# Rounding every third piece of the feed-forward weights by two compares, on GpSimd and VectorE, in a fused Mamba and BitNet layer

## The diff under test

Pieces "q" with j % 3 == 1 (32 of 96) are rounded in another way. GpSimd compares 2w with the mean and writes 0 or 1 in bf16 into one of two new buffers `big`; VectorE, one step later, compares w with minus half the mean and subtracts: (w < -mean/2) - (2w > mean), which is minus the rounded weight, as fp8. ScalarE leaves these pieces out. For the other pieces ScalarE's sign gets scale -1 and bias +1.5 * 2^23, so that all stored weights are negated, and the factors by which gate, up and down products are scaled are negated as well (new columns 6 to 8 of `swbc`; 9 to 11 hold minus half the mean). The number of buffers of the ring `hC`, RHC, goes from 5 to 3. The helper `by_sign(j)` is true for the pieces that ScalarE does not round.

```diff
--- before.py
+++ after.py
@@ -123,7 +123,7 @@
     OL = [3, 3, 4, 4, 7, 7, 8, 8, 10, 10, 14, 14, 17, 18, 19, 19]
     LO = [2, 19]
     AHEAD = 2
-    RDA, RH, RHC, RD, RT = 6, 3, 5, 2, 2
+    RDA, RH, RHC, RD, RT = 6, 3, 3, 2, 2
     RU, RS, RG, RUN, RW = 20, 26, 22, 6, 8
 
     mstk = ExitStack()
@@ -150,6 +150,7 @@
     Cball = salloc(mstk, "Cball", [128, RUN * 1024], BF16)
     Cbc = [Cball[:, i * 1024:(i + 1) * 1024] for i in range(RUN)]
     esp = salloc(mstk, "esp", [128, 2 * CH], F32)
+    big = [salloc(mstk, "big%d" % i, [128, 1024], BF16) for i in range(2)]
     delta_t = [salloc(mstk, "delta_t%d" % i, [128, 2 * CH], BF16) for i in range(RD)]
     du_t = [salloc(mstk, "du_t%d" % i, [128, 2 * CH], BF16) for i in range(2)]
     duT = [salloc(mstk, "duT%d" % i, [128, 2 * CH], BF16) for i in range(RT)]
@@ -165,8 +166,8 @@
     xrel = [salloc(mstk, "xrel%d" % i, [128, 512], F32) for i in range(2)]
     smt = [salloc(mstk, "smt%d" % i, [128, 512], F32) for i in range(3)]
     acc = salloc(mstk, "acc", [128, 96], F32)
-    swrow = salloc(mstk, "swrow", [1, 112], F32)
-    swbc = salloc(mstk, "swbc", [128, 6], F32)
+    swrow = salloc(mstk, "swrow", [1, 116], F32)
+    swbc = salloc(mstk, "swbc", [128, 12], F32)
 
     wpf = ([guT[:, i * 2048:(i + 1) * 2048].bitcast(F32) for i in range(3)]
            + [gu[i // 2][:, i % 2 * 2048:(i % 2 + 1) * 2048].bitcast(F32) for i in range(4)])
@@ -281,6 +282,10 @@
     def on_act(j):
 
         return j % 8 in (0, 3, 5)
+
+    def by_sign(j):
+
+        return j % 3 == 1
 
     def wsrc(j):
 
@@ -435,6 +440,7 @@
     ve_scan = sem("ve_scan")
     ve_gate = sem("ve_gate")
     ve_sw = sem("ve_sw")
+    ve_sign = sem("ve_sign")
     ve_cmb = sem("ve_cmb")
     ve_gmx = sem("ve_gmx")
     ve_fq = sem("ve_fq")
@@ -462,7 +468,7 @@
             return po_wo, j + 1
         if kind == "a":
             return (ac_abs if on_act(j) else ve_abs), len([i for i in range(j + 1) if on_act(i) == on_act(j)])
-        return ac_sign, j + 1
+        return (ve_sign if by_sign(j) else ac_sign), len([i for i in range(j + 1) if by_sign(i) == by_sign(j)])
 
     def landed(pc):
 
@@ -793,8 +799,8 @@
                     t.matmul(ps[0:1, 0:96], ones1[:], acc[:], start=True, stop=True).then_inc(pe_tile, 1)
                 if k == K_WS2:
                     ps = bank(("ws", 2))
-                    t.wait_ge(ve_sw, 6)
-                    t.matmul(ps[:, 0:6], onesr[:], swrow[0:1, 102:108], start=True, stop=True).then_inc(pe_tile, 1)
+                    t.wait_ge(ve_sw, 8)
+                    t.matmul(ps[:, 0:12], onesr[:], swrow[0:1, 102:114], start=True, stop=True).then_inc(pe_tile, 1)
                 if k in gt_at:
                     g, i = gt_at[k]
                     ps = bank(("gt", (g, i)))[:].bitcast(FP16)
@@ -989,7 +995,7 @@
                     s.activation(xq16[:], xt[i % 2][:], AF.Identity, bias=csts[:, 3:4],
                                  scale=lst[i % 2][:, 20:21]).then_inc(ac_xq, 1)
                 for kind, j in piece_at.get(k - 1, []):
-                    if kind != "q":
+                    if kind != "q" or by_sign(j):
                         continue
                     if j == 0:
                         s.wait_ge(wo_out[0], 16 * 16)
@@ -998,7 +1004,7 @@
                         s.wait_ge(wq_out[j % 4], 16 * (j // 4))
                     s.wait_ge(po_prep, j + 1)
                     s.activation(wp8[j % 4].bitcast(FP8), wpf[buf_of[kind, j]], AF.Sign, bias=csts[:, 2:3],
-                                 scale=1.0, saturate=False).then_inc(ac_sign, 1)
+                                 scale=-1.0, saturate=False).then_inc(ac_sign, 1)
                 for kind, j in piece_at.get(k, []):
                     w = wpf[buf_of[kind, j]]
                     if kind == "a" and on_act(j):
@@ -1025,7 +1031,7 @@
 
             v.memset(csts[:, 0:1], 1e-5).then_inc(ev_cst, 1)
             v.memset(csts[:, 1:2], 1.0).then_inc(ev_cst, 1)
-            v.memset(csts[:, 2:3], -M32).then_inc(ev_cst, 1)
+            v.memset(csts[:, 2:3], M32).then_inc(ev_cst, 1)
             v.memset(csts[:, 3:4], M16).then_inc(ev_cst, 1)
             v.memset(onesr[:], 1.0).then_inc(ev_cst, 1)
             v.memset(ones1[:], 1.0)
@@ -1123,9 +1129,11 @@
                     v.tensor_single_scalar(swrow[0:1, 102:105], swrow[0:1, 99:102], 1e-5, ALU.max).then_inc(ve_sw, 1)
                     v.wait_ge(ve_sw, 5)
                     v.reciprocal(swrow[0:1, 105:108], swrow[0:1, 102:105]).then_inc(ve_sw, 1)
+                    v.tensor_scalar_mul(swrow[0:1, 108:111], swrow[0:1, 102:105], -1.0).then_inc(ve_sw, 1)
+                    v.tensor_scalar_mul(swrow[0:1, 111:114], swrow[0:1, 102:105], -0.5).then_inc(ve_sw, 1)
                 if k == K_WS2 + 1:
                     ps, free = tile(("ws", 2))
-                    v.tensor_copy(swbc[:], ps[:, 0:6]).then_inc(free, 1)
+                    v.tensor_copy(swbc[:], ps[:, 0:12]).then_inc(free, 1)
                 if starts_group(k + 1) is not None:
                     g = starts_group(k + 1)
                     if g == 0:
@@ -1136,7 +1144,7 @@
                     v.wait_ge(ve_sx, 2 * g + 2)
                     for i in range(4):
                         v.tensor_single_scalar(fst[:, 36 + i:37 + i], invsx[:, 2 * g + i % 2:2 * g + i % 2 + 1],
-                                               swbc[:, i // 2:i // 2 + 1], ALU.mult).then_inc(ve_cmb, 1)
+                                               swbc[:, 6 + i // 2:7 + i // 2], ALU.mult).then_inc(ve_cmb, 1)
                 if k - 1 in gu_at and gu_at[k - 1][2] == 1:
                     g, f, _, m = gu_at[k - 1]
                     ps, free = tile(("gu", (g, f, 1, m)))
@@ -1154,6 +1162,15 @@
                     sl = gu[m][:, f * 512:(f + 1) * 512]
                     v.scalar_tensor_tensor(sl, ps[:], fst[:, 38 + m:39 + m], gsb[m][:], ALU.mult,
                                            ALU.mult).then_inc(free, 1)
+                for kind, j in piece_at.get(k - 1, []):
+                    if kind == "q" and by_sign(j):
+                        half = wsrc(j)[0] + 9
+                        v.wait_ge(po_prep, j + 1)
+                        if j >= 4:
+                            v.wait_ge(wq_out[j % 4], 16 * (j // 4))
+                        v.scalar_tensor_tensor(wp8[j % 4].bitcast(FP8), wpf[buf_of[kind, j]], swbc[:, half:half + 1],
+                                               big[j // 3 % 2][:], ALU.is_lt, ALU.subtract,
+                                               saturate=False).then_inc(ve_sign, 1)
                 for kind, j in piece_at.get(k, []):
                     w = wpf[buf_of[kind, j]]
                     if kind == "a" and not on_act(j):
@@ -1245,7 +1262,7 @@
                     if g >= 1:
                         v.wait_ge(*evicted(("dn", (g - 1, 1, 1))))
                     for m in range(2):
-                        v.tensor_scalar(fst[:, 42 + m:43 + m], fst[:, 18 + m:19 + m], swbc[:, 2:3], 1.0 / 127.0,
+                        v.tensor_scalar(fst[:, 42 + m:43 + m], fst[:, 18 + m:19 + m], swbc[:, 8:9], 1.0 / 127.0,
                                         ALU.mult, ALU.mult).then_inc(ve_fq, 1)
 
         @block.gpsimd
@@ -1296,7 +1313,14 @@
                         g_.wait_ge(*landed((kind, j)))
                         if j == 0:
                             g_.wait_ge(*evicted(("ws", 2)))
-                        g_.tensor_scalar(w, w, swbc[:, 3 + mat:4 + mat], M32, ALU.mult, ALU.add).then_inc(po_prep, 1)
+                        if by_sign(j):
+                            if j >= 7:
+                                g_.wait_ge(*used((kind, j - 6)))
+                            g_.tensor_scalar(big[j // 3 % 2][:], w, 2.0, swbc[:, mat:mat + 1], ALU.mult,
+                                             ALU.is_gt).then_inc(po_prep, 1)
+                        else:
+                            g_.tensor_scalar(w, w, swbc[:, 3 + mat:4 + mat], M32, ALU.mult,
+                                             ALU.add).then_inc(po_prep, 1)
                 if 0 <= k < NSLOT:
                     u = k // 64 * 4 + k % 4
                     g_.wait_ge(ve_scan, 2 * k + 2)
```

## What the kernel has to compute

```python
x  = L0_attn_x                                  # (4, 4096, 1024)
xn = _layernorm(x)

def _weight_quant(w):
    scale = 1.0 / jnp.clip(jnp.mean(jnp.abs(w)), 1e-05)
    return jnp.clip(jnp.round(w * scale), -1.0, 1.0) / scale
def _act_quant(x):
    scale = 127.0 / jnp.clip(jnp.max(jnp.abs(x), axis=-1, keepdims=True), 1e-05)
    return jnp.clip(jnp.round(x * scale), -128.0, 127.0) / scale
def _bitlinear(x, w):
    return jnp.einsum('bsi,oi->bso', _act_quant(x), _weight_quant(w))

ffn = _bitlinear(silu(_bitlinear(xn, w_gate)) * _bitlinear(xn, w_up), w_down)  # 1024 -> 4096 -> 1024

# scan branch, d_inner 2048, 16 states, chunks of 256 tokens
xc, res = split(xn @ W_in.T + b_in); u = silu(conv3(xc))
dlt, Bm, Cm = split(u @ W_x.T); delta = softplus(dlt @ W_dt.T + b_dt)
h[t] = exp(delta * A) * h[t-1] + delta * Bm * u;  y = sum_n(h * Cm)
mamba = (y * silu(res)) @ W_out.T + b_out

out = x + mamba + ffn
```

## Baseline

| | |
|---|---|
| time, median of 3 | 2215.2 us (2213.1 to 2217.18) |
| the profiled execution: time, span of its slowest core | 2210.77 us, 2208.6 us |
| ScalarE busy | 1778.8 us (81%) |
| TensorE busy | 1741.4 us (79%) |
| VectorE busy | 1722.0 us (78%) |
| GpSimd busy | 1482.8 us (67%) |
| rounding on ScalarE (L1000), first to last start | 427.8 to 773.1 us |

### One profiled run, no edit

How to read it: one execution, slowest core, us unless ns; L and a number is a source line. 1 busy time by engine, 2 the same in 40 slices (tenths; PEclk the granted TensorE clock), 3 DMA queues, 4 the chain that set the end, 5 groups by cost and what they waited for, 6 DMA issues and landing times.

```text
span 2208.6 us, 45940 instructions; the slowest of 8 cores (2188.3 to 2208.6 us)
## 1 busy us (share of the span) xinstructions
PE 1741.4 (79%) x11276; PEld 1073.0 (49%) x11276; DVE 1722.0 (78%) x2183; ACT 1778.8 (81%) x3379; POOL 1482.8 (67%) x884
## 2 busy tenths in 40 slices
PE   4356655655558779988898899799979989988997
PEld 3234443423334455655465556555555556545543
DVE  6469989845556787896699778889878988997980
ACT  4399988877989987897689879888887988986850
POOL 3245667867878776676568756775676778888661
PEclk9678877677778999999999999999999999999999
DMA  9969999699888768434942575356736466338538
GB/s 295 287 193 290 297 290 291 192 298 288 270 244 267 240 236 273 159 129 150 294 155 96 189 265 177 119 184 210 244 119 211 145 224 207 133 112 259 181 108 283
DMA packets 160467, 474.90 MB, mean 215 GB/s; under 512 B 20485, under 2 KB 37141, under 8 KB 160154
## 3 DMA queue, kind: packets, MB, share of 16 engines
q1 hardware_dynamic: 160218, 471.99, 67.0%
HBM read 425.70 MB, written 46.22 MB: 214 GB/s over the span
## 4 chain that ended last, share of the span: by engine, by line
PE 38%; ACT 20%; DMA 16%; issue 12%; DVE 7%; POOL 4%; SPq 3%; ACTq 0%; DVEq 0%; POOLq 0%
PE psD L812 11%; ACT dAb L826 8%; PE psD L703 8%; DMA s_w<-guT 6%; PE psDB L662 4%; DMA wring<-s_win 4%; PE psY L686 4%; DVE hbuf L1023 3%; PE psD L741 3%; PE psD L709 3%; PE psD L749 2%; POOL hCall L1306 2%; ACT guT L1000 2%; DMA wring<-s_w 2%; ACT L826 1%
## 5 line engine op out<-in xcount | busy, mean ns | idle before, releaser
L1306 POOL TENSOR_TENSOR hCall<-hbuf,Cball 128x1024 bf16<-128x1024 bf16 x512 | 1085.5, 2122 | 460.1 <-DVE hbuf L1023 408.1
L1023 DVE TENSOR_TENSOR_SCAN hbuf<-dAb,psDB 128x512 bf16<-128x512 bf16 x1024 | 1207.8, 1205 | 85.2 <-PE psDB L662 72.2
L826 ACT ACTIVATE dAb<-delta_t,alneg 128x255 bf16<-128x255 bf16 x2048 | 871.4, 496 | 2.0 <-DVE hbuf L1023 0.8
L662 PE MATMUL psDB<-diagall,duT 128*128 128x256 bf16 x2048 | 403.5, 290 | 181.6 <-DVE hbuf L1023 164.1
L812 PE MATMUL psD<-wring,xqf 128*128 128x512 fp8e4 x2048 | 493.6, 384 | 27.5 <-ACT duT L890 13.0
L662 PEld LDWEIGHTS psDB<-diagall,duT 128*128 128x128 bf16 x2048 | 193.5, 102 | 325.3 <-issue 235.3
L686 PE MATMUL psY<-hCall,eye 128*128 128x256 bf16 x2048 | 335.8, 290 | 14.7 <-DVE gated L1201 12.1
L812 PEld LDWEIGHTS psD<-wring,xqf 128*128 128x128 bf16 x2048 | 197.0, 99 | 235.2 <-issue 53.0
L703 PE MATMUL psD<-wring,guT 128*128 128x512 fp8e4 x1024 | 244.0, 382 | 21.7 <-DMA wring<-s_w 12.0
L686 PEld LDWEIGHTS psY<-hCall,eye 128*128 128x128 bf16 x2048 | 210.0, 104 | 60.8 <-issue 23.2
L741 PE MATMUL psD<-xnsc,wring 128*128 128x258 bf16 x1024 | 159.0, 307 | 74.2 <-DMA wring<-s_win 43.5
(11 more groups left out here) (130 smaller groups left out, 1908.9 us busy)
## 6 DMA issues: line engine op xcount, KB each, us to landing
wring<-s_w SPq DMA_DIRECT2D x256, 512.0 KB, 6.2
wring<-s_wout SPq DMA_DIRECT2D x128, 512.0 KB, 6.6
wring<-s_win SPq DMA_DIRECT2D x112, 512.0 KB, 6.7
gu<-w_ffn SPq DMA_DIRECT2D x104, 512.0 KB, 10.2
guT<-w_ffn SPq DMA_DIRECT2D x88, 512.0 KB, 7.8
s_w<-guT SPq DMA_DIRECT2D x96, 128.0 KB, 6.4
gu<-w_inh SPq DMA_DIRECT2D x17, 512.0 KB, 14.4
xt<-xh SPq DMA_DIRECT2D x16, 512.0 KB, 7.2
```

The source lines that it names most:

```text
L662: mm = t.matmul(psDB[(2 * n + h) % 3][:].rearrange("p (n t) -> p n t", n=2)[:, :, tb * 128:(tb + 1) * 128], duT[Q // 2 % RT][:, (Q % 2 * 2 ...
L826: s.activation(dAb[n % RDA][:, i * CH + 1:(i + 1) * CH], delta_t[Q // 2 % RD][:, Q % 2 * CH + 1:(Q % 2 + 1) * CH], AF.Exp, bias=0.0, scale ...
L1023: v.tensor_tensor_scan(hbuf[k % RH][:, h * 512:(h + 1) * 512], dAb[k % RDA][:, h * 512:(h + 1) * 512], psDB[(2 * k + h) % 3][:], 0.0, ALU. ...
L1306: g_.tensor_tensor(hC[k % RHC][:], hbuf[k % RH][:], Cbc[u % RUN][:], ALU.mult).then_inc(po_mul, 1)
```

## Forecast, written ahead of the run

From 420 to 780 us it saw first the four-buffer store path, then ScalarE from 660 us, as the limit. Relief of -9 us and +2 us for the ring gave about -7 us: 2208 us, range 2190 to 2228.

## On the chip

New time over old: 1.0213, so slower.

The changed kernel takes 2257.7 us (median of 4 runs, 2253.3 to 2271.04) against 2216.19 us for the kernel before in the same comparison. The ratio to before is 1.0213, with a 95% interval of 1.0187 to 1.0239: slower by 2.1%, some 47 us by this ratio (the medians themselves differ by 41.5 us). All ratios here leave out executions in which the cores of one die show a lower granted clock of TensorE (down to 0.79, against about 0.91) and take longer.

The account below looks back on a forecast made before the run.

Parts of the forecast that it names:

- GpSimd's new operation: GpSimd's operation on the changed pieces, about 420 to 780 us: stays one pass, counted as unchanged.
- VectorE's operation: 32 fused operations on 1024 float elements added to VectorE: estimated at 1.26 us each, 40 us in all.
- ScalarE's relief: ScalarE-bound part, 600 to 780 us: 16 roundings or 18 us leave ScalarE, half comes through: -9 us.
- the four small buffers for rounded weights: First half of 420 to 780 us: ScalarE may write piece j only after piece j-4's store lands; nothing won there.
- The shorter ring: GpSimd's products, whole kernel: three buffers for five make GpSimd wait more for TensorE's sums, mostly in slack: +2 us.
- The strongest way to the other side: VectorE's store waits hold up scans, three-deep ring ties GpSimd to TensorE in dense stages: 2228 us; chance of slower 0.28.

## Afterwards

### Why the prediction was wrong

The prediction was 2208 us, 7 us faster than before; the kernel takes 2257.7 us against 2216.2 before, a ratio of 1.0213.

**GpSimd's new operation was counted as unchanged, one pass of 1.12 us. This is the step that failed, and the main cause of the loss.** The compare (multiply by 2, then greater than the mean) takes 3.70 us on 128x1024 elements, against 1.12 us for multiply and add. Over 32 pieces that is 32 x 2.58 = 83 us more on an engine that was busy for 283 of the 360 us between 420 and 780 us. In the changed kernel it is busy for 359 of them. No row that the prediction read had a compare in it, so the term was put at nothing without a price; and GpSimd was already busy for 49.8 of 60 us at 660 to 720 us. With an add in place of the compare, and all else of the change kept, the ratio to before was 0.9984 (0.9946 to 1.0022): the loss is gone. With the compare alone put into the kernel before it was 1.0075 (1.0037 to 1.0114), about 17 us. The cost is that of the compare and not of the bf16 output: with a float output written in place it took 3.70 us as well, and the add with a bf16 output took 1.12.

The Trainium skill, page "GPSIMD Engine Reference", section "4.1 Engine selection", calls GpSimd's operations with one input "roughly line-rate". The traces agree for multiply and add (1.12 us for 1024 elements, 1.1 ns each, beside 1.28 us for VectorE's operation of two inputs) and differ for multiply and compare (3.70 us, 3.6 ns each); the measurement decides.

**VectorE's operation was estimated at 1.26 us and not as something that two engines share.** Its own length was right: 1.28 us where GpSimd did nothing, in the kernel with the add in place of the compare. In the changed kernel its median is 3.0 us. It is released by GpSimd's compare, by which time GpSimd is 0.2 us into its next operation, a product of 2.12 us. VectorE's operation ends 1.08 us after that product, and GpSimd's operation behind it takes 2.09 us in place of 1.12. GpSimd so loses 0.97 us for each of the 32 pieces, 31 us in all; with the compare's 83 us this is the whole growth of its busy time, 114 us (1482.8 to 1596.4).

The Trainium skill, page "SBUF — State Buffer", section "SBUF: two separate sides", bears on this: VectorE and GpSimd share a pair of ports as an exclusive lock, which a VectorE operation takes in a fast mode or when it has two inputs from SBUF (the second against a GpSimd operation that reads SBUF), and whoever comes second waits for the whole instruction. For two inputs the trace agrees: VectorE's operation ended 1.08 us after a product of GpSimd that had begun 0.2 us before it.

With one tensor input VectorE's operation still took turns with GpSimd's. It ended 0.55 us after the product in place of 1.08, and GpSimd's next operation took 1.56 us in place of 2.09. The ratio fell from 1.0213 to 1.0107 (1.0037 to 1.0177), and the stage of the rounding by 16.2 us. By the same section of the Trainium skill, an operation with one input takes the pair only in a fast mode. The halved time fits such a mode, but no run shows it.

**How the two add up.** The rounding stage (first to last preparation of a piece on GpSimd, median of the cores) took 340.9 us before, 359.6 us with the compare alone, 386.1 us with the change. GpSimd was busy for 272.8, 355.1 and 385.2 us of it. So the compare's 82 us first used up GpSimd's idle time and made the stage 19 us longer, with 4.5 us of idle time left; the 30 us that the holds added on top had nowhere to go and made the other 26. The hold by itself cost nothing measurable: with the add in place of the compare VectorE's operation still took 1.97 us in the mean and still lengthened GpSimd's, by 27 us in all over the span, with GpSimd busy for 299.0 us of a stage of 341.1. In the full stage nearly each microsecond counted: with one tensor input for VectorE's operation GpSimd's busy time fell by 17.1 us and the stage by 16.2.

**ScalarE's relief was counted at -9 us.** The relief itself came: about 30 us less busy time, of the 36 counted. With the add in place of the compare, so with GpSimd under its limit, the kernel was at 0.9984 (0.9946 to 1.0022) of before, and its stage was as long as before, 341.1 us against 340.9. A gain of half the relief is not confirmed, though 9 us lie inside the interval. VectorE there waits 74.4 us for stores of rounded pieces to land, where ScalarE had waited 37.6 us before. This fits the reading that the four small buffers for rounded weights limit the first half of the stage, in which relief of ScalarE wins nothing; no run changed their number, so it is not shown.

**The shorter ring was counted at +2 us.** Alone it gave 0.9974 (0.994 to 1.0008), no loss, although GpSimd waited 137.5 us for TensorE's sums over the whole span, against 44.1 before. That part was rightly taken as small.

**The strongest way to the other side was named wrongly too.** It put 2228 us on VectorE's waits for stores and on the ring. In the changed kernel VectorE waited 12.9 us for stores and 66.8 us for GpSimd's compare between 420 and 800 us, and in the rounding stage GpSimd had no wait for TensorE's sums.

What stays open: why the compare takes three times the add, and whether the 5 us by which the part behind the stage was longer belong to the change; no run isolates them, and the cores of that profile differ by more.

### What to carry to other kernels

The number of elements alone did not give the price of a pass on GpSimd here: look for a row of the same operation, and where the trace has none, put a higher price beside the lower one, or measure the operation first. An engine that looks free at 67% over the span may be at 79% in the stage that matters; add the new work to its busy time of that stage before asking which engine is relieved. A VectorE operation that is released by GpSimd starts just when GpSimd begins its next one, and here both paid, with two SBUF inputs and with one: give such a pair its price on both engines, and expect it to show once GpSimd is full.

### What the runs showed of the hardware that was not expected

- GpSimd, 128x1024 float input: multiply and add 1.12 us, multiply and greater-than 3.70 us, to bf16 and to float alike.
- A VectorE operation with two SBUF inputs (1.28 us alone) waited for a GpSimd product to end and then held up the next GpSimd operation (2.09 us in place of 1.12, or 3.08 in place of 2.12 for a product).
- With one float SBUF input VectorE's compare to fp8 took turns with GpSimd as well: for 1024 elements it ended 0.55 us after the product, in place of 1.08, and GpSimd's next operation took 1.56 us.
- VectorE's scans, which read one input from SBUF and one from PSUM, kept their 1.21 us beside GpSimd's products in all kernels.
